# Attention's fills of one shared bank laid out anew: ranks, logits and q's turn in other places between V products

## The edit

Each job gets a place in its slot: before the turns, before the V products, between the first and the second V product, or last. Ranks move from slot 3 of a chunk (behind the V product) to slot 4 (before the turns); logits from slot 4 to slot 5. The first turn of xn (XT 0) moves ahead of the slot's turns, and q's first turn (QT 0) goes between two V products instead of behind both. In the first slot of a half that has new turns, the V product of the half before now precedes them. VectorE's placing of tokens and GpSimd's scatters, and with them the list of early experts' steps, start one slot later; VectorE places earlier within its slot; GpSimd does the last two rotation steps ahead of its normalisation. ScalarE empties in the new order of the jobs.

```diff
--- before.py
+++ after.py
@@ -827,13 +827,20 @@
     N_ANGLE, N_K, N_CONST = 16 * 2, 16 * (3 + REP * KD), 16 * 12
     LN, ROPE = 2 * TI + 1, 6
 
-    jobs_at = [[("XT", 0, 1), ("XT", 1, 1)], [("Q", 0, 1)], [("Q", 1, 1), ("NT", 0, -2)],
-                [("NT", 1, -2), ("RK", 0, -3)], [("LG", 0, -2)], [], [("OUT", 0, -1), ("QT", 0, 1)],
-                [("OUT", 1, -1), ("QT", 1, 1)]]
-    CHOOSE_AT, SHARE_AT, PLACE_AT, GAP_AT, SCATTER_AT = (22, 22, 24, 24), 26, 27, 25, 28
-
-    def jobs(g):
-        return [(kind, g // HT + ahead, i) for kind, i, ahead in jobs_at[g % HT] if 0 <= g // HT + ahead < NC]
+    BEFORE_TURNS, BEFORE_PRODUCTS, BETWEEN, LAST = range(4)
+    jobs_at = [[("XT", 0, 1, BEFORE_TURNS), ("XT", 1, 1, LAST)],
+               [("Q", 0, 1, BEFORE_PRODUCTS)],
+               [("Q", 1, 1, BEFORE_PRODUCTS), ("NT", 0, -2, LAST)],
+               [("NT", 1, -2, BEFORE_PRODUCTS)],
+               [("RK", 0, -3, BEFORE_TURNS)],
+               [("LG", 0, -2, BEFORE_PRODUCTS)],
+               [("OUT", 0, -1, BEFORE_PRODUCTS), ("QT", 0, 1, BETWEEN)],
+               [("OUT", 1, -1, BEFORE_PRODUCTS), ("QT", 1, 1, LAST)]]
+    CHOOSE_AT, SHARE_AT, PLACE_AT, GAP_AT, SCATTER_AT = (22, 22, 24, 24), 26, 28, 25, 29
+
+    def jobs(g, place=None):
+        return [(kind, g // HT + ahead, i) for kind, i, ahead, at in jobs_at[g % HT]
+                if 0 <= g // HT + ahead < NC and place in (None, at)]
 
     nth = {job: n for n, job in enumerate(job for g in range(FIRST, TOTAL) for job in jobs(g))}
     C5, C6, C7 = NC - 3, NC - 2, NC - 1
@@ -1062,12 +1069,14 @@
                 pool.wait_ge(consts, N_CONST)
             if g == -2:
                 mask_values(0)
-            if 0 <= g - 1 < TOTAL:
+            if q != ROPE_AT[-1] and 0 <= g - 1 < TOTAL:
                 normalise(g - 1)
             if 0 <= c + 1 < NC:
                 for k in range(ROPE):
                     if q == ROPE_AT[k]:
                         rope(c + 1, k)
+            if q == ROPE_AT[-1] and 0 <= g - 1 < TOTAL:
+                normalise(g - 1)
             if 0 <= c < NC and q == 1:
                 pool.wait_ge(xn_ready, TI * c + TI)
                 tt(xa[c % X_RING][:], xa[c % X_RING][:], bo_bc[:].unsqueeze(1).to_broadcast([P, TI, DM]),
@@ -1188,6 +1197,23 @@
                 steps_of.gate_up(1, g)
             steps_of.rest(2)
 
+        def job_out(kind, k, i):
+            if kind == "XT":
+                act.wait_ge(xt_done, KD * k + i + 1)
+                if i == 0 and k:
+                    act.wait_ge(q_done, 2 * k)
+                a.activation(xnT[:, i, :], job_bank, ACT.Copy).then_inc(emptied, 1)
+            if kind == "QT":
+                act.wait_ge(qt_done, KD * k + i + 1)
+                if k >= 2:
+                    act.wait_ge(s_done, HT * (k - 2) + HT)
+                a.activation(qT[:, k % 2, i, :], job_bank, ACT.Copy, scale=SCALE).then_inc(emptied, 1)
+            if kind == "NT":
+                act.wait_ge(nt_done, KD * k + i + 1)
+                if i == 0 and k:
+                    act.wait_ge(lg_done, k)
+                a.activation(xn2T[:, i, :], job_bank, ACT.Copy).then_inc(emptied, 1)
+
         def slot(g):
             if g == TOTAL:
                 return drain()
@@ -1198,24 +1224,13 @@
                 head_out(g // TI - 2)
             if 0 <= g < TOTAL:
                 exps(g)
+            for kind, k, i in jobs(g, BEFORE_TURNS):
+                job_out(kind, k, i)
             for h, u in units(g):
                 turned(h, u)
-            for kind, k, i in jobs(g):
-                if kind == "XT":
-                    act.wait_ge(xt_done, KD * k + i + 1)
-                    if i == 0 and k:
-                        act.wait_ge(q_done, 2 * k)
-                    a.activation(xnT[:, i, :], job_bank, ACT.Copy).then_inc(emptied, 1)
-                if kind == "QT":
-                    act.wait_ge(qt_done, KD * k + i + 1)
-                    if k >= 2:
-                        act.wait_ge(s_done, HT * (k - 2) + HT)
-                    a.activation(qT[:, k % 2, i, :], job_bank, ACT.Copy, scale=SCALE).then_inc(emptied, 1)
-                if kind == "NT":
-                    act.wait_ge(nt_done, KD * k + i + 1)
-                    if i == 0 and k:
-                        act.wait_ge(lg_done, k)
-                    a.activation(xn2T[:, i, :], job_bank, ACT.Copy).then_inc(emptied, 1)
+            for at in (BEFORE_PRODUCTS, BETWEEN, LAST):
+                for kind, k, i in jobs(g, at):
+                    job_out(kind, k, i)
             k = chunk_at(g, GAP_AT)
             if k is not None:
                 gap_root(k)
@@ -1545,6 +1560,8 @@
                     values(f)
             if g in LIST_AT:
                 list_early(LIST_AT.index(g))
+            if chunk_at(g, PLACE_AT) is not None:
+                place(chunk_at(g, PLACE_AT))
             if 0 <= c + 2 < NC:
                 if q == 3:
                     dve.wait_ge(x_loaded, 16 * (c + 3))
@@ -1565,8 +1582,6 @@
                     choose(chunk_at(g, CHOOSE_AT[part]), part)
             if chunk_at(g, SHARE_AT) is not None:
                 share_out(chunk_at(g, SHARE_AT))
-            if chunk_at(g, PLACE_AT) is not None:
-                place(chunk_at(g, PLACE_AT))
             if q == 0 and 0 <= c - 2 < NC:
                 shift(c - 2, nmr2, mv2, rstd2, rstd2_ready, nmr2_ready)
         return slot
@@ -1757,15 +1772,22 @@
                 pe.wait_ge(k_blocks, KD * HP)
             if 0 <= g + 1 < TOTAL:
                 scores(g + 1)
+            for kind, c, i in jobs(g, BEFORE_TURNS):
+                job(kind, c, i)
+            if g % TI == 1:
+                for h, u in products(g):
+                    times_v(h, u)
             for h, u in units(g):
                 turn(h, u)
-            todo = jobs(g)
-            ahead = 1 if g < TOTAL else 0
-            for kind, c, i in todo[:ahead]:
+            for kind, c, i in jobs(g, BEFORE_PRODUCTS):
                 job(kind, c, i)
-            for h, u in products(g):
+            for h, u in products(g)[:1] if g % TI != 1 else ():
                 times_v(h, u)
-            for kind, c, i in todo[ahead:]:
+            for kind, c, i in jobs(g, BETWEEN):
+                job(kind, c, i)
+            for h, u in products(g)[1:]:
+                times_v(h, u)
+            for kind, c, i in jobs(g, LAST):
                 job(kind, c, i)
             if g == START:
                 keys()
```

## The computation

```python
x = x + mamba(layernorm(x))
# cross-attention on the context
xn = layernorm(x)
q = rope((xn @ Wq.T + bq).reshape(B, T, 16, 16), position_ids)
k, v = (ctx @ Wk.T + bk), (ctx @ Wv.T + bv)
attn = softmax(einsum('bthd,bmhd->bhtm', q, k) / 4)
x = x + einsum('bhtm,bmhd->bthd', attn, v).reshape(B, T, 256) @ Wo.T + bo
# experts: the two best of eight for each token
h = layernorm(x)
probs = softmax(h @ gate_w.T)
topw, sel = top_k(probs, 2); topw = topw / sum(topw)
x = x + sum over the two experts e of topw * (up_e * gelu(gate_e)) @ down_w[e].T
```

## Where the time went without the edit

| what | value |
|---|---|
| median of three runs | 1998.87 us (1994.34 to 1999.3) |
| profiled execution | 2000.04 us, span 1998.2 us |
| TensorE (PE) busy over the span | 1864.8 us (93%) |
| VectorE (DVE) | 1171.9 us (59%) |
| ScalarE (ACT) | 1109.1 us (56%) |
| GpSimd (POOL) | 1099.1 us (55%) |
| scores (L1660), first and last start | 913.0 and 1190.1 us |

### One profiled run, no edit

How to read it: one execution, slowest core, us unless ns; L and a number is a source line. 1 busy time by engine, 2 the same in 40 slices (tenths; PEclk the granted TensorE clock), 3 DMA queues, 4 the chain that set the end, 5 groups by cost and what they waited for, 6 DMA issues and landing times.

```text
span 1998.2 us, 29515 instructions
## 1 busy us (share of the span) xinstructions
PE 1864.8 (93%) x10630; PEld 1523.0 (76%) x10630; DVE 1171.9 (59%) x1785; ACT 1109.1 (56%) x2162; POOL 1099.1 (55%) x806
## 2 busy tenths in 40 slices
PE   5898999989999999988999988999999999999998
PEld 2666777768686867766666667788888888888897
DVE  4899999999999999985678773211111111111111
ACT  2898989899999999944777764111111111111111
POOL 1687888878787878845667873432222222222131
PEclk8899999999999999999999999999999999999999
DMA  3121211212121113101111128654434434434461
GB/s 106 52 65 43 65 53 48 71 44 75 44 75 44 64 44 96 51 22 48 32 33 43 33 69 234 215 159 114 146 112 114 148 109 118 144 109 128 125 219 38
DMA packets 98133, 177.21 MB, mean 89 GB/s; under 512 B 24212, under 2 KB 68628, under 8 KB 87733
## 3 DMA queue, kind: packets, MB, share of 16 engines
q1 hardware_dynamic: 82308, 156.63, 23.6%
q0 software_dynamic: 15680, 18.69, 5.8%
HBM read 152.81 MB, written 22.82 MB: 88 GB/s over the span
## 4 chain that ended last, share of the span: by engine, by line
PE 50%; DVE 4%; ACT 3%; issue 2%; POOL 1%; DMA 0%; another core or an unknown queue 0%; POOLq 0%; DVEq 0%; ACTq 0%
PE m_ps L1985 24%; PE m_ps L2004 12%; PE m_ps L1660 2%; PE m_ps L1609 2%; PE m_ps L1685 2%; PE m_ps L1671 1%; ACT t_probs L1110 1%; PE m_ps L1595 1%; PE m_ps L1967 1%; PE m_ps L1602 1%; PE m_ps L600 1%; PE m_ps L708 1%; PE m_ps L617 1%; PE m_ps L1616 1%; ACT m_a_ring L395 1%
## 5 line engine op out<-in xcount | busy, mean ns | idle before, releaser
L350 POOL TENSOR_TENSOR m_hc_ring<-m_h_ring,m_c_bc 128x1024 f32<-128x1024 f32 x256 | 605.2, 2373 | 120.5 <-DVE m_h_ring L508 103.0
L1985 PE MATMUL m_ps<-e_xT,e_w 128*128 128x256 f32 (+1 forms) x2560 | 501.6, 357 | 0.0
L1985 PEld LDWEIGHTS m_ps<-e_xT,e_w 128*128 128x128 f32 x2560 | 441.7, 191 | 50.4 <-issue 1.3
L1890 POOL DMA_INDIRECT out<-e_y,e_who x71 | 113.4, 1598 | 532.3 <-DVE e_y L1940 434.7
L395 ACT ACTIVATE m_a_ring<-m_delta,m_negA 128x512 f32<-128x512 f32 x512 | 367.3, 718 | 42.0 <-DVE m_h_ring L508 41.2
L600 PEld LDWEIGHTS m_ps<-m_ident,m_bxT 128*128 128x128 f32 x2048 | 237.0, 142 | 195.5 <-DVE m_h_ring L508 100.3
L600 PE MATMUL m_ps<-m_ident,m_bxT 128*128 128x128 f32 x2048 | 321.2, 280 | 60.3 <-DVE m_h_ring L508 53.9
L407 ACT ACTIVATE m_bxT<-m_uT,m_bT 128x512 f32<-128x512 f32 x512 | 365.4, 714 | 0.0
L1931 DVE TENSOR_TENSOR e_hT<-e_gact,m_ps 128x512 f32<-128x512 f32 x142 | 97.7, 688 | 434.7 <-ACT e_gact L1913 418.9
L508 DVE TENSOR_TENSOR_SCAN m_h_ring<-m_a_ring,m_carry,m_ps 128x512 f32<-128x512 f32 x256 | 315.6, 1267 | 20.2 <-PE m_ps L600 11.8
L508 DVE TENSOR_TENSOR_SCAN m_h_ring<-m_a_ring,m_ps 128x512 f32<-128x512 f32 x256 | 302.2, 1208 | 24.1 <-PE m_ps L600 15.5
(11 more groups left out here) (209 smaller groups left out, 2089.7 us busy)
## 6 DMA issues: line engine op xcount, KB each, us to landing
e_w<-in_gate_up_w SPq DMA_DIRECT2D x80, 1024.0 KB, 6.8
m_c_bc<-c_rows SPq DMA_DIRECT2D x32, 1024.0 KB, 5.9
e_w<-in_down_w SPq DMA_DIRECT2D x8, 1024.0 KB
m_x_in<-in_x SPq DMA_DIRECT2D x8, 512.0 KB, 6.7
m_x_res<-in_x SPq DMA_DIRECT2D x8, 512.0 KB, 7.6
x<-m_x_res SPq DMA_DIRECT2D x8, 512.0 KB, 2.9
t_xa<-x SPq DMA_DIRECT2D x8, 512.0 KB
out<-t_xa SPq DMA_DIRECT2D x8, 512.0 KB
```

Of the source, the lines that this page charges most:

```text
L350: p.tensor_tensor(hc_ring[:, k % HC, :, :], h_ring[:, n % 2, e:e + 2, :], c_bc[:, n, :].unsqueeze(1).to_broadcast([P, 2, CT]), ALU.mult).t ...
L1890: nc.gpsimd.indirect_dma_start(out=rows_of(s, out), out_offset=bass.IndirectOffsetOnAxis(ap=who[:, tile:tile + 1], axis=0), in_=y[:, s % 2 ...
L1985: last = t.matmul(gu_bank(s, g, which)[:, f * wide:(f + 1) * wide], w1[s % W1_RING][:, c, lo:lo + P], xT[:, s % 2, c, 0:wide], start=(c == ...
```

## Expected

The prediction took TensorE as the limit in attention, with only its pauses to be won: of 14.0 us of waits 4 us stand, and 10 us off 1998.9 gives 1989 us, range 1981 to 1998; chance of faster 0.62.

## On the chip

About level: a run takes 0.47% less time than it did.

| what | before | after |
|---|---|---|
| median of ten runs each | 1997.87 us (1994.34 to 2000.96) | 1989.22 us (1984.43 to 1992.42) |
| ratio to before, 95% interval | | 0.9953 (0.9944 to 0.9961) |
| span of the profiled execution | 1998.2 us | 1988.2 us |
| start of the first scores to start of the last | 276.3 us | 264.7 us |
| start of the last scores to the end | 808.7 us | 810.1 us |

The ratio stands for about 9.4 us. All of it lies between the first and the last scores of attention, where 11.6 us went; behind them 1.4 us came back.

The account below looks back on a forecast made before the run.

Parts of the forecast that it names:

- The limit: In attention, TensorE is the limit, busy 47.30 of 50 us from 1050 to 1100 us; only its pauses can be won.
- The pauses that should go: In attention, waits on the job bank and a half's first probabilities, together 14.0 us; 10 us should go.
- The cover: A V product between q's turn and its scores gives about 0.9 us of cover against their 0.69 us wait.
- The 4 us to stay: Part of the waits at xn's turns and a new half's probabilities was let stand: 4 us of 14.0 us.
- The strongest way to no gain: In attention, q's earlier first turn waits 2.1 us for GpSimd's rotation in 7 chunks: 14.7 us back, about 2004 us.
- VectorE's emptying in the same place: VectorE's emptying of the output projection, named with the late rotation in the about 2004 us case, without its own size.
- The drain: In the drain, GpSimd has one scatter more and the early list is a slot later: nothing to 2 us.

## Review

### Why the prediction was right, and where its steps were off

The kernel was forecast at 1989 us and took 1989.22 us. So close a match is partly luck. The forecast took 10 us off 1998.87 us; in ten runs the kernel before took 1997.87 us, attention gave 11.6 us and the part behind it took back 1.4 us.

**The limit.** The forecast took TensorE as the only limit in attention, and its pauses as all that could be won. That held but for 1.3 us of shorter busy time: from the first to the last scores the kernel lost 11.6 us (276.3 to 264.7 us); TensorE's idle time there fell from 21.5 to 11.2 us, and the time lost to the low clock was 5.1 us both times. The main cause of the gain is that jobs on the shared bank, and the scores, no longer stand right behind the job whose emptying they wait for: three such waits fell from 11.5 to 1.4 us.

**The pauses that should go.** Of 14.0 us of waits, 10 us were to go and 4 us to stay. 10.5 us went and 3.5 us stayed: the scores' wait for q 4.1 to 0 us, the ranks' 3.0 to 0, xn's second turn 4.4 to 1.4, the normalised probabilities 2.5 to 2.1. The cover worked as reckoned: a V product behind q's turn is about 0.9 us against a wait of 0.69. With q's turn put back behind both products the wait returned at 4.8 us in seven chunks; with ranks and logits put back a slot earlier, 3.1 us in five. The 4 us to stay were expected in the last two of these waits together, undivided; xn's turn gave most of what these gave. V products ahead of the new half's turns brought little against the kernel before: with them behind those turns again, and xn's first turn too, the wait for probabilities was 3.8 us and that for xn 5.1. Outside these four waits about as much came as went: 1.8 us for the rotation and 0.9 us for normalised rows fell away, and a new wait of 2.1 us and some short ones came. That the idle time fell by just about the 10 us forecast, 10.3 us, is luck to that extent.

**The strongest way to no gain.** It was priced at 14.7 us: q's turn, a V product earlier, waits 2.1 us for GpSimd's rotation in each of seven chunks. This didn't come: 0.3 us, in one chunk. The step that was off is that the one wait of 2.1 us was taken as possible in each chunk, though it stands for the first chunk alone (it ends at 945.26 us of the kernel before), and that GpSimd's new order, the last two rotation steps ahead of normalising, was not reckoned at all. With normalising put back ahead of the last two rotation steps, the rotation was still late in the first chunk only (1.4 us), but the wait for VectorE to empty the output projection rose from 2.2 to 5.5 us. The new order is worth 4.6 us of this stretch less low clock in one trace: 3.3 us through VectorE, one small operation of which lasts 1.2 us less ahead of each of the three emptyings, and 1.1 us through the rotation in the first chunk. The forecast named VectorE's emptying in the same place, but without this cause.

**What it left out.** The parts don't add up: put back one by one, q's turn is worth 3.9 us of stretch less low clock, ranks and logits 6.0, the first slots 2.5, GpSimd's order 4.6, together 17.0 us, against 11.6 us for the whole. One thing they share is the wait for the output projection's bank, which was 0.4 to 5.5 us in these kernels; whether it makes up the difference isn't shown. With ranks and logits put back, part of the 6.0 us is not theirs: the early list came a slot earlier there too, its steps stood ahead of that emptying on VectorE, and TensorE waited 3.1 us for it in one place, against 1.2 us in the changed kernel. And in the last chunk a new wait of 2.1 us stands, a V product behind ScalarE's copy of the head outputs:

```profile
1161.28 2.08 ACT L1109 ACTIVATE t_xn2s<-t_xa,t_nmr,t_rstd 128x256 f32<-128x256 f32 x4
1163.26 0.57 ACT L1134 ACTIVATE t_oT<-m_ps 128x512 f32<-128x512 f32 x1
...
1163.97 3.57 PE L1700 MATMUL m_ps<-t_pT,t_v_all 128*128 128x512 f32 x4 [2.10 <-ACT t_oT L1134]
```

These are rows of ScalarE and TensorE in the changed kernel: the copy starts only behind 2.08 us of normalising. Before, the same slots of that chunk had two waits, 0.99 us for probabilities and 0.94 us for the normalised rows, so little was lost; the pause only changed its place.

**The drain.** It was put at nothing to 2 us lost. From the start of the last scores to the end it lost 1.4 us (808.7 to 810.1 us); low clock left out, it lost 3.1 us up to the sixth expert step's token turn (128.7 to 131.8 us), more than was allowed. With the scatters alone a slot earlier that was 128.3 us. The later scatters are thus the likely cause, not a shown one.

### What to carry to other kernels

Where many jobs share one bank, look at each job for what empties the job before it and how long that takes, and put work of at least that length, which needs neither, between the two: here 0.7 us of wait was covered by one V product of 0.9 us. When the limiting engine gets denser, check the order of work on the engines beside it: its waits then hang on them. And judge a gain of half a per cent by the idle time and the waits of the stretch, with the low-clock time taken out: ten runs of the changed kernel lay 8.0 us apart, and each part was worth 2.5 to 6.0 us.

### What the runs showed of the hardware

- VectorE was held by GpSimd. Adding a constant to 128x4 numbers took 0.17 us behind the last scores, with GpSimd idle (1219.90 us in the changed kernel), and 1.01 and 2.17 us in attention, with GpSimd at work, and ended 0.03 us behind a GpSimd operation. The Trainium skill, SBUF — State Buffer, Who interferes with whom, says that GpSimd shares a pair of ports with VectorE and that the later of two operations that need it fully blocks; the 1.01 us agree. The 2.17 us go further: VectorE was not let in at the end of the operation that it met (normalising, to 1074.00 us) but only behind the next one, the rotation step from 1073.94 us. It was let in where GpSimd paused (1075.21 to 1075.28), but also at a seam where the records overlap as well (the rotation to 1037.41, normalising from 1037.37 us in the changed kernel). What decides it at a seam is open.
- The granted clock fell to 0.50 in one to three spells of about 1.7 us lost each between the first and the last scores (1.7 us in the run with q's turn put back, 5.1 us before and after). In the changed kernel one fall came at about 1106.1 us, behind 0.60 us of waiting that ended at 1103.2 us; with q's turn put back the same wait was 0.67 us and no fall followed. What decides it stays open.
- Behind the last scores ScalarE stood still with no event of an engine to release it, for 7.4 us up to 1215.56 us in the changed kernel and for 13.0 us up to 1300.90 us in the kernel before; the places differ from run to run. Their cause is open.
